# Layer 3 of a four-layer network: routing moved into the attention, token order inverted by one-hot products

**Profile.** How to read it: one execution, slowest core, us unless ns; L and a number is a source line. 1 busy time by engine, 2 the same in 40 slices (tenths; PEclk the granted TensorE clock), 3 DMA queues, 4 the chain that set the end, 5 groups by cost and what they waited for, 6 DMA issues and landing times. The chain is left out here.

```text
span 2525.8 us, 37688 instructions
## 1 busy us (share of the span) xinstructions
PE 2036.9 (81%) x12717; PEld 1718.4 (68%) x12724; DVE 1511.9 (60%) x3422; ACT 1127.5 (45%) x2503; POOL 894.6 (35%) x678
## 2 busy tenths in 40 slices
PE   3898944549999899999699989679978979835990
PEld 3787842237777677777588867568978968733880
DVE  4988857747888887777553126644434454463552
ACT  2777734436777667777313533113322322211550
POOL 3666522344455444444200000253244240035414
PEclk8999985769999999999899999779999989956995
DMA  5000010020000000000152010022222130003423
GB/s 175 14 18 14 6 44 0 0 82 5 9 5 9 22 5 10 5 9 1 37 189 82 0 42 17 36 103 106 76 76 108 46 101 34 17 34 107 150 66 108
DMA packets 57890, 124.24 MB, mean 49 GB/s; under 512 B 10860, under 2 KB 36477, under 8 KB 54534
## 3 DMA queue, kind: packets, MB, share of 16 engines
q1 hardware_dynamic: 30566, 86.25, 9.8%
q10 hardware_dynamic: 21024, 19.15, 2.4%
q0 software_dynamic: 6144, 16.79, 2.1%
HBM read 96.46 MB, written 25.69 MB: 48 GB/s over the span
## 5 line engine op out<-in xcount | busy, mean ns | idle before, releaser
L937 POOL TENSOR_TENSOR c_probs<-c_probs,c_rsums 128x1024 f32<-128x1024 f32 x128 | 242.3, 1894 | 259.3 <-DVE c_rsums L1023 259.3
L113 POOL TENSOR_TENSOR rstd<-var,minus_half 128x2 f32<-128x2 f32 (+2 forms) x46 | 41.4, 899 | 563.7 <-DVE var L101 563.7
L1027 DVE TENSOR_TENSOR c_probsT<-bank,c_probsT 128x1024 fp32r<-128x1024 f32 x128 | 156.0, 1219 | 137.8 <-ACT c_probsT L1143 137.4
L1138 ACT ACTIVATE c_probs<-bank,c_negmax 128x512 f32<-128x512 f32 x256 | 174.5, 685 | 44.9 <-DVE c_negmax L1019 44.2
L1143 ACT ACTIVATE c_probsT<-bank 128x1024 fp32r<-128x1024 f32 x128 | 131.3, 1026 | 82.9 <-PE bank L1277 82.9
L1019 DVE TENSOR_REDUCE c_negmax<-bank 128x2 f32<-128x1024 f32 x128 | 155.9, 1218 | 3.0 <-PE bank L1268 1.1
L291 POOL TENSOR_TENSOR a_probs<-a_probs,a_rsums 128x1024 f32<-128x1024 f32 x64 | 121.7, 1902 | 100.4 <-DVE a_rsums L362 100.4
L1292 PE MATMUL bank<-c_probsT,c_v 128*128 128x256 f32 x1024 | 141.2, 292 | 9.7 <-DVE c_probsT L1027 3.9
L1277 PE MATMUL bank<-ident,c_probs 128*128 128x128 f32 x1024 | 136.5, 277 | 15.2 <-POOL c_probs L937 8.0
L1292 PEld LDWEIGHTS bank<-c_probsT,c_v 128*128 128x128 f32 x1024 | 129.3, 194 | 20.2 <-issue 11.9
L1277 PEld LDWEIGHTS bank<-ident,c_probs 128*128 128x128 f32 x1024 | 114.1, 142 | 32.5 <-issue 20.0
(11 more groups left out here) (484 smaller groups left out, 6099.5 us busy)
## 6 DMA issues: line engine op xcount, KB each, us to landing
f_w_stage<-in_L_w SPq DMA_DIRECT2D x9, 2176.0 KB, 7.9
d_pieces<-in_L_tw SPq DMA_DIRECT2D x32, 512.0 KB, 4.5
h_w_stage<-in_L_w SPq DMA_DIRECT2D x8, 1024.0 KB, 5.2
x_sorted<-zero SPq DMA_DIRECT2D x1, 4992.0 KB, 21.2
y_sorted<-h_y ACTq DMA_DIRECT2D x39, 128.0 KB, 1.7
y_sorted<-f_y ACTq DMA_DIRECT2D x38, 128.0 KB, 1.7
h_xs<-x_sorted ACTq DMA_DIRECT2D x35, 128.0 KB, 2.1
f_xs<-x_sorted ACTq DMA_DIRECT2D x34, 128.0 KB, 2.0
```

The source lines that it names most:

```text
L937: pool.tensor_tensor(probs[:, U % NB], probs[:, U % NB], rsums[:, U % 4].unsqueeze(2).to_broadcast([P, 2, SK]), ALU.mult)\
L1027: dve.tensor_tensor(probsT[:, :, 1, U % TPB], turned_p, probsT[:, :, 0, U % TPB].bitcast(F32), ALU.subtract)\
L1138: act.activation(probs[:, U % NB, par], s_p[U % 2][:, par], ACT.Exp, bias=negmax[:, U % 4, par:par + 1], accum_out=sums[:, U % 4, par:par ...
```

**Starting point.**

| | us |
| --- | --- |
| median of 3 timed runs | 2539.43 (2532.69 to 2540.09) |
| the profiled execution | 2527.54 |
| its span in the profile | 2525.8 |
| TensorE busy in it | 2036.9 (81%) |
| VectorE busy | 1511.9 (60%) |
| GpSimd busy | 894.6 (35%) |
| load of one expert's weights, 1024 KB, from issue to landing | 5.2 |

**Task.**

```python
x = x + _L3_xattn_ref(_layernorm(x, axis=-1), ctx_1024, ...)
x = x + _L3_ffn_ref(_layernorm(x, axis=-1), ...)

def _L3_xattn_ref(c, q, w_cq, b_cq, w_c, b_c, w_q, b_q, W_l, b_l):
    s = (c @ w_c + b_c)[:, :, None] + (q @ w_q + b_q)[:, None, :] + einsum('bcd,bqd,d->bcq', c, q, w_cq) + b_cq
    c2q_att = einsum('bcq,bqd->bcd', softmax(s, axis=2), q)
    b_att = softmax(max(s, axis=2), axis=1)
    q2c_att = einsum('bc,bcd->bd', b_att, c)[:, None, :]
    return concatenate([c, c2q_att, c * c2q_att, c * q2c_att], axis=-1) @ W_l.T + b_l

def _L3_ffn_ref(x, norm_weight, gate_w, w1, b1, w2, b2):   # 8 experts, hidden 512, top 2
    tokens = (x * rsqrt(mean(x * x, axis=-1) + 1e-6) * norm_weight).reshape(-1, 256)
    gate_scores, expert_idx = top_k(tokens @ gate_w.T, 2)
    combine = zeros((T, 8)).at[arange(T)[:, None], expert_idx].add(softmax(gate_scores, axis=-1))
    out = sum over e of combine[:, e:e+1] * (gelu(tokens @ w1[e].T + b1[e]) @ w2[e].T + b2[e])
    return x + out
```

**Modification.** The expert stage and the attention of layer 3 share a set of routing tiles. The attention's loop over pairs is unrolled, and from the second pair on it also does the routing of the pair before: normalising, storing the normalised rows in token order to HBM, turning, logits, choice. The four first experts' weights are loaded and split during the attention. In the expert stage, the last pair's routing is followed by the ranks, and then by an inversion: for each of the 32 groups of 128 (token, choice) pairs a one-hot matrix of the lane within the tile, multiplied on TensorE with a one-hot matrix of the tile that carries the token's number in two parts. The result is, for each tile and lane, the token's number. With it GpSimd gathers each tile's rows by an indirect DMA, 39 in all, and, after the weights of experts 4 to 7 are split, scatters each finished tile's rows to the row of their (token, choice). The logits are computed in plain fp32 from unsplit operands, b2 is added as the tile is taken from PSUM, and the results come back in four plain chunks, each added to X and stored.

```diff
+TILES2, TILES3 = [(2 * TOK + n * (P - 1)) // P for n in (E2, E3)]
+W3 = KD * F3 + F3 // P * D
+SLOTS3 = 4
+PAIR = 2 * TPB
 GQ = 4
...
+def split_weights(pool, ro, s):
+    pool.wait_ge(ro.w_loaded, 16 * s + 16)
+    pool.sem_inc(ro.w_taken, 1)
+    k = s % SLOTS3
+    pool.tensor_copy(ro.w_split[:, k, 0], ro.w_stage[:]).then_inc(ro.w_high, 1)
+    pool.wait_ge(ro.w_high, s + 1)
+    pool.tensor_tensor(ro.w_split[:, k, 1], ro.w_stage[:], ro.w_split[:, k, 0].bitcast(F32), ALU.subtract).then_inc(ro.w_ready, 1)
+def load_weights(sp, ro, d, s):
+    if s:
+        sp.wait_ge(ro.w_ready, s)
+    sp.dma_start(ro.w_stage[:], d["L3_w"][:, s, 0:W3]).then_inc(ro.w_loaded, 16)
+def store_normed(sp, sh, ro, i):
+    sp.wait_ge(ro.xt_ready, i + 1)
+    rows = sh.x_rows.rearrange("(p t) d -> p t d", t=NT)
+    sp.dma_start(rows[:, i * PAIR:(i + 1) * PAIR, :], ro.xt[:, i % 2]).then_inc(ro.x_stored, 16)
+def route_statistics(dve, sh, ro, i):
+    dve.wait_ge(ro.x_added, 2 * i + 2)
+    for t in range(PAIR):
+        ins = dve.bn_stats(ro.bn6[:, t, :], x_tile(sh, i * PAIR + t))
+    ins.then_inc(ro.stats, 1)
+    dve.wait_ge(ro.stats, 2 * i + 1)
+    for t in range(PAIR):
+        ins = dve.bn_aggr(ro.mv[:, t, :], ro.bn6[:, t, :])
+    ins.then_inc(ro.stats, 1)
+    dve.wait_ge(ro.stats, 2 * i + 2)
+    dve.tensor_scalar(ro.var[:, 0:PAIR], ro.mv[:, :, 1], LN_EPS, None, ALU.add)
+    dve.tensor_scalar(ro.var[:, PAIR:2 * PAIR], ro.mv[:, :, 1], 1.0 + RMS_EPS, LN_EPS * RMS_EPS, ALU.mult, ALU.add)\
+       .then_inc(ro.var_ready, 1)
+def route_power(pool, sh, ro, i):
+    pool.wait_ge(ro.var_ready, i + 1)
+    pool.tensor_tensor(ro.rstd[:], ro.var[:], sh.minus_half[:, 0:2 * PAIR], ALU.pow).then_inc(ro.rstd_ready, 1)
+def route_apply(dve, sh, ro, i):
+    dve.wait_ge(ro.rstd_ready, i + 1)
+    if i >= 2:
+        dve.wait_ge(ro.x_stored, 16 * (i - 1))
+        dve.wait_ge(ro.xtT_ps, KD * (i - 1))
+    for t in range(PAIR):
+        ins = dve.tensor_scalar(ro.xt[:, i % 2, t], x_tile(sh, i * PAIR + t), ro.mv[:, t, 0:1], ro.rstd[:, PAIR + t:PAIR + t + 1],
+                                ALU.subtract, ALU.mult)
+    ins.then_inc(ro.xt_ready, 1)
+    if i:
+        dve.wait_ge(ro.x_grown, i)
+    dve.tensor_scalar(ro.grow[:], ro.rstd[:, 0:PAIR], 1.0, None, ALU.add)
+    dve.scalar_tensor_tensor(ro.shift[:], ro.mv[:, :, 0], -1.0, ro.rstd[:, 0:PAIR], ALU.mult, ALU.mult).then_inc(ro.shift_ready, 1)
+def route_turn(pe, sh, ro, out, i):
+    pe.wait_ge(ro.xt_ready, i + 1)
+    for c in range(KD):
+        for t in range(PAIR):
+            ins = pe.transpose(out[c][:, t * P:(t + 1) * P], ro.xt[:, i % 2, t, c * P:(c + 1) * P], sh.ident[:])
+        ins.then_inc(ro.xtT_ps, 1)
+def route_keep(act, sh, ro, out, i):
+    act.wait_ge(ro.logits_ps, i)
+    for c in range(KD):
+        act.wait_ge(ro.xtT_ps, KD * i + c + 1)
+        act.activation(ro.xtT[:, c], out[c][:], ACT.Copy, scale=ro.nw[:, c:c + 1]).then_inc(ro.xtT_ready, 1)
+    act.wait_ge(ro.shift_ready, i + 1)
+    for t in range(PAIR):
+        x = x_tile(sh, i * PAIR + t)
+        ins = act.activation(x, x, ACT.Identity, bias=ro.shift[:, t:t + 1], scale=ro.grow[:, t:t + 1])
+    ins.then_inc(ro.x_grown, 1)
+def route_logits(pe, ro, out, i):
+    pe.wait_ge(ro.xtT_ready, KD * i + KD)
+    for t in range(PAIR):
+        ins = product(pe, out[:, t * NE:(t + 1) * NE], [ro.xtT[:, c, t * P:(t + 1) * P] for c in range(KD)],
+                      [ro.wr[:, c] for c in range(KD)])
+    ins.then_inc(ro.logits_ps, 1)
+def route_choose(dve, ro, out, i, step):
+    at = slice(i * PAIR, (i + 1) * PAIR)
+    dve.wait_ge(ro.logits_ps, i + 1)
+    for t in range(PAIR):
+        ins = dve.max(ro.top[:, i * PAIR + t], out[:, t * NE:(t + 1) * NE])
+    step(ins)
+    for t in range(PAIR):
+        ins = dve.max_index(ro.topi[:, i * PAIR + t], ro.top[:, i * PAIR + t], out[:, t * NE:(t + 1) * NE])
+    ins.then_inc(ro.logits_read, 1)
+    dve.wait_ge(ro.logits_read, i + 1)
+    step(dve.tensor_copy(ro.topf[:, at], ro.topi[:, at]))
+    iota_e = ro.iota_t[:, 0:NE].unsqueeze(1).to_broadcast([P, PAIR, NE])
+    dve.tensor_tensor(ro.first[:, at], iota_e, ro.topf[:, at, 0:1].to_broadcast([P, PAIR, NE]), ALU.is_equal)
+    step(dve.tensor_tensor(ro.second[:, at], iota_e, ro.topf[:, at, 1:2].to_broadcast([P, PAIR, NE]), ALU.is_equal))
+    dve.tensor_tensor(ro.chosen[:, at], ro.first[:, at], ro.second[:, at], ALU.add).then_inc(ro.chosen_ready, 1)
...
+        def _(sp):
+            def load_context(i):
+                for a in range(2):
+                    if i:
+                        sp.wait_ge(ctx_used[a], i)
+                    sp.dma_start(ctxT[:, a], d["ctxT"][:, bass.ds((2 * i + a) * KD, KD), :]).then_inc(ctx_loaded[a], 16)
+                    sp.dma_start(cx[:, a], d["ctx"][:, bass.ds((2 * i + a) * TPB, TPB), :]).then_inc(ctx_loaded[a], 16)
+            for dst, name in WEIGHTS:
+                sp.dma_start(dst[:], d[name]).then_inc(w_loaded, 16)
+            load_context(0)
+            load_weights(sp, ro, d, 0)
+            sp.dma_start(ro.wr[:], d["L3_wr"]).then_inc(ro.s_loaded, 16)
+            sp.dma_start(ro.nw[:], d["L3_nw"]).then_inc(ro.s_loaded, 16)
+            sp.dma_start(sh.b1_rows.rearrange("e (c p) -> p (e c)", p=P), d["L3_w"][:, :, W3:W3 + F3 // P],
+                         allow_slow_non_contiguous=True).then_inc(ro.b1_laid, 16)
+            sp.dma_start(ro.b2_rows[:], d["L3_b2"].unsqueeze(0).to_broadcast([P, E3, D])).then_inc(ro.s_loaded, 16)
+            load_context(1)
+            load_weights(sp, ro, d, 1)
+            sp.wait_ge(ro.b1_laid, 16)
+            sp.dma_start(ro.b1_rows[:], sh.b1_rows.unsqueeze(0).to_broadcast([P, E3, F3])).then_inc(ro.s_loaded, 16)
+            for i in range(1, PAIRS):
+                store_normed(sp, sh, ro, i - 1)
+                if i + 1 < PAIRS:
+                    load_context(i + 1)
+                    load_weights(sp, ro, d, i + 1)
+        @block.gpsimd
+        def _(pool):
+            layernorm_pool(pool, sh, stats_ready, rstd_ready, 0, n=2 * TPB)
...
+            for i in range(PAIRS):
+                if i + 1 < PAIRS:
+                    layernorm_pool(pool, sh, stats_ready, rstd_ready, i + 1, n=2 * TPB)
+                if i:
+                    route_power(pool, sh, ro, i - 1)
+                split_weights(pool, ro, i)
...
+            def do_pair(i):
...
+                if i + 1 < PAIRS:
+                    statistics(i + 1)
+                if i:
+                    route_statistics(dve, sh, ro, i - 1)
...
+                if i:
+                    route_apply(dve, sh, ro, i - 1)
+                else:
+                    route_tables(dve, sh, ro, step)
...
+                if i + 1 < PAIRS:
+                    normalize(i + 1)
+                if i:
+                    route_choose(dve, ro, xnT_p[0], i - 1, step)
...
+                    dve.tensor_tensor(xb, xb, xo[:, a].rearrange("p t d -> p (t d)"), ALU.add).then_inc(ro.x_added, 1)
...
+                if i:
+                    route_turn(pe, sh, ro, xnT_p, i - 1)
+                add_to_out(c2qT, 1)
+                if i == 1:
+                    pe.wait_ge(ro.s_loaded, 16 * 4)
+                if i:
+                    route_logits(pe, ro, xnT_p[0], i - 1)
...
+def l3_experts(nc, sh, d, ro, steps):
...
+        def _(sp):
+            store_normed(sp, sh, ro, LAST)
+            for s in range(SLOTS3, E3):
+                load_weights(sp, ro, d, s)
+            sp.wait_ge(scattered, 16 * TILES)
+            for q in range(GQ):
+                for k in range(2):
+                    rows = sh.y_rows[k * TOK:(k + 1) * TOK, :].rearrange("(p t) d -> p t d", t=NT)
+                    sp.dma_start(y_of[k][:, chunk(q)], rows[:, chunk(q), :]).then_inc(ro.y_loaded[q], 16)
+            for q in range(GQ):
+                sp.wait_ge(ro.summed, 2 * q + 2)
+                sp.dma_start(sh.out[:, chunk(q), :], tiles(sh.X[:], NT)[:, chunk(q), :]).then_inc(ro.out_stored, 16)
+            sp.wait_ge(ro.out_stored, 16 * GQ)
+        @block.gpsimd
+        def _(pool):
+            route_power(pool, sh, ro, LAST)
+            pool.wait_ge(ro.x_stored, 16 * (LAST + 1))
+            pool.wait_ge(ro.index_ready, 1)
+            for n in range(TILES):
+                if n >= XG:
+                    pool.wait_ge(gathered[n % XG], 16 * (n // XG))
+                pool.indirect_dma_start(out=xs[:, n], out_offset=None, in_=sh.x_rows[:, :],
+                                        in_offset=bass.IndirectOffsetOnAxis(ap=x_row[:, n:n + 1], axis=0)).then_inc(gathered[n % XG], 16)
+            pool.wait_ge(ro.table_ready, 1)
+            for s in range(SLOTS3, E3):
+                e = s - SLOTS3
+                pool.wait_ge(ro.down_ps, pool.value_load(ends[0:1, e:e + 1], min_val=1, max_val=TILES))
+                split_weights(pool, ro, s)
+            for n in range(TILES):
+                pool.wait_ge(ro.y_ready, n + 1)
```

(274 more changed lines are left out.)

422 lines of the change are left out of this document (228 added, 194 removed).

**Effect.** The edit saved 3.1% of the run time.

| | before | after |
| --- | --- | --- |
| median of the timed runs, us | 2539.8 (4 runs) | 2459.7 (4 runs) |
| ratio, 95% interval | | 0.9693 (0.9675 to 0.9712) |
| span of the profiled execution, us | 2525.8 | 2457.3 |

The kernel is 80.1 us faster by the medians, 68.5 us by the two spans: the profiled execution of before took 2527.5 us, some 12 us less than the median of that kernel's runs, the one of after 2459.0 us. What follows is accounted from the traces, so against the 68.5 us.

What follows compares the result with a forecast made beforehand. The prediction took TensorE to bound the attention pairs and pace the tile loop, idling between and after them for routing and serial indirect DMAs. 12 - 76 + 1 - 24 = -87 us took 2539.4 to 2452 us, between 2432 and 2482.

Steps and rivals of the forecast that it cites:

- forecast -76 us: Stretch from VectorE's last add to the first tile's transpose: 114 us shrinks to about 38 us.
- the 11 us forecast: Ahead of the loop: the inversion by one-hot compares and products takes about 11 us.
- forecast +1 us: Tile loop: bias add moving to VectorE is hidden, 1 us added; gathers every 1.26 us don't pace 3.8 us per tile.
- The slower outcome: Loop: VectorE's traffic holds indirect DMAs to about 3.6 us each, delaying splits and scatters; about 2630 us, chance slower 0.04.
- forecast -24 us: After the loop: the tail falls from 57 us to 33 us.
- caught up as forecast: Tile loop: GpSimd's scatters, begun after its last weight split, should at 1.26 us a tile just catch up before loop end.
- The forecast's own terms, 4, 21, 3.3 and 4 us: Tail: last scatter and landing 4, plain loads 21, one chunk's sum (two rows of 1.67), quarter of the store 4 us.
- forecast +12 us: Attention: routing's transposes, narrow products and waits add 4 us for each of three pairs.
- beside this: Attention: the weight splits run on GpSimd alongside the pairs' added routing work; no time was added for them.
- 3 us of work and 1 us of waits a pair: Attention: eight transposes and eight narrow products, some 3 us, plus waits for VectorE's longer queue; 4 us a pair taken.
- the window of 35 us called a middle pair: Attention: a middle pair of batches was said to keep TensorE busy 33.40 of 35.00 us.
- The forecast of -87 us: Whole kernel: 12 - 76 + 1 - 24 us, from 2539.4 to about 2452 us; chance faster 0.94.

**Why the prediction was right in its direction and wrong in two terms.**

The main cause of the gain: the row DMAs that GpSimd issues one after another, 32 scatters ahead of the tile loop and 32 gathers behind it in the kernel before, no longer hold up the loop's first tile and the final sums as a block; they run beside the loop. With the first tile held until all 39 gathers had landed the kernel after took 45.9 us more (2505.6 us), and with all scatters held to the loop's end 43.7 us more (2503.4 us). The early routing adds less: with it taken out of the attention and put back behind it, the kernel took 15.4 us more, 40.4 us longer ahead of the loop and 21.3 us shorter in the attention.

- **Ahead of the loop: forecast -76 us, measured -77.9 us.** From the attention's last addition to the first tile the kernel went from 114.2 to 36.3 us. Two parts make it: the overlap of the gathers (the first tile started 46.9 us later without it) and the early routing of three pairs (40.4 us longer without it). The inversion takes some of it back: 11.8 us from the destinations at 2266.2 to the row indices at 2278.0, about the 11 us forecast.
- **The loop: forecast +1 us, measured +1.6 us.** Adding the expert's bias as the tile leaves PSUM is hidden, and gathers at 1.25 us a tile don't pace a loop of 3.9 us. The slower outcome, in which VectorE's work would hold each indirect DMA to 3.6 us, didn't come: beside the loop a gather took 0.95 us and 0.30 us of issue, a scatter 0.97 and 0.30 us.
- **The tail: forecast -24 us, measured -32.2 us.** The scatters caught up as forecast. The mis-sized term is the results' loads: 4 MB were priced at 21 us ahead of the last chunk's sum, from the 5.2 us of a 1 MB weight load. From the first load to the last chunk's sum it took 14.9 us (2435.4 to 2450.3): the first chunk was there after 4.9 us, and the four chunks' sums then ran back to back in 13.3 us, so the rest of the loads was hidden behind VectorE. The forecast's own terms, 4, 21, 3.3 and 4 us, also add up to 32 us and not to the 33 us that it used.
- **The attention: forecast +12 us, measured +37.6 us. The step that failed is the sentence that the weight splits run on GpSimd "beside this".** They don't: in three pairs GpSimd's subtraction over 128 x 2048 values held VectorE's scaling of the probabilities from 0.35 us to as much as 4.66 us, TensorE waited 5 us, and its next products ran at a granted clock of 0.50. With the split moved a few microseconds to where VectorE has nothing to do, the attention fell from 173.2 to 153.1 us and the kernel to 2433.9 us, 25.8 us less by the medians and 23.7 us by the traces, of which 3.8 us is an attention that began earlier. The other 17.5 us, against the 12 us forecast, lie almost all in the three pairs that route, and about half of them is two groups of products at a lower granted clock (0.68 on the mean), which the forecast of 3 us of work and 1 us of waits a pair left out. With the routing taken out and the splits left, the attention took 151.9 us: 16.3 us for the splits, 21.3 us for the routing, by the other order of removal. About half of the growth is each.
- A row was misread as well: the window of 35 us called a middle pair is longer than one. The pairs of before end 30.6 us apart. TensorE is busy for 29.0 us of that, so the reading that it has little slack stands.

The forecast of -87 us came close to the -80.1 us of the medians because misses offset one another: 25.6 us too little for the attention, 8 us too little for the tail, and a trace of before that is 12 us shorter than that kernel's usual run. That closeness is luck; against the traces' -68.5 us the forecast was 18.5 us too hopeful. The runs of before spread from 2530.6 to 2542.1 us, and the mean granted clock goes with it: 0.902 in the profiled execution, which was faster than all of these, 0.900 in the two fastest others, 0.895 to 0.898 in the rest. Why the clock differs is open.

The Trainium skill, "SBUF — State Buffer", section "Who interferes with whom", says that VectorE's second pair of SBUF ports is GpSimd's too, and that an instruction of either engine which needs it holds it to its end while the other is fully blocked; `tensor_scalar` in a two-port mode and operations with two SBUF inputs are among those that need it. The trace agrees: in the kernel after, the third pair's scaling ended 0.14 us after GpSimd's pass, and with the routing put back behind the attention an addition of X, with both inputs in SBUF, ended 0.54 us after it. The mode in which the scaling ran doesn't show in the trace. The same section of the Trainium skill says that a VectorE instruction with at most one SBUF input outside those modes doesn't contend. The trace agrees there too: in the tile loop the addition of the bias b1, which reads one operand from PSUM, took 0.69 us at 2331.6 with a split running on GpSimd and 0.69 us at 2324.4 without.

**What to carry to other kernels.**

Indirect DMAs issued one at a time are cheap beside work that takes longer per tile (1.25 us against 3.9 us here) and dear when the first tile or the last result waits for all of them: invert the order so that each tile asks for its own rows. Before GpSimd is given a long elementwise pass beside a stage, look which VectorE instructions there read and write SBUF alone, and place the pass where VectorE idles. A wait on TensorE's path can cost more than its length: here three waits of some 5 us, 14.0 us longer together than without the meeting, came with 7.7 us more in the transposes and products right behind them, as the granted clock fell to 0.50 there.

**What the runs showed of the hardware that was not expected.**

- A GpSimd pass of 4.5 us stopped a VectorE instruction of 0.35 us for the rest of its length, with no data between them.
- After such a stall of 5.2 us the granted clock read 0.50, the lower level of 1.2 GHz, from 2174.0 to 2182.0, and 16 matmuls took 6.46 us in place of 3.72 us; without the stall they took 3.72 us in the same pair. In the second and fourth pair the same 16 matmuls took 5.84 and 6.09 us behind the stall and still 5.41 us without it, so there most of their slowness has another cause.
- The clock also fell at the start of some pairs: the 16 score matmuls, 3.70 us in the last three pairs of before and with the routing taken out of the attention, took 5.34 to 5.39 us in seven of the twelve such pairs of the four runs that route there. In three of these runs the attention's code is the same, and it was the second and third pair, the second alone, or the third alone. So the fall came only with the routing, and not always; what in the routing brings it on wasn't isolated.
- Plain loads and stores of 4 KB per partition row moved 327 GB/s over the 13.3 us of the sums, several at a time, against 200 GB/s for the 1 MB weight load in 5.2 us.
